# First stage of a layer-norm, attention and dequantised-FFN kernel: order of weight loads, K and V products, and the number of Q heads made there

## The edit

The load of Wkv waits for the first x block, the loads of Wq for the third. In the tile loop, the K and V product of tile t-1 is cut into pieces of 10, 10 and 12 matmuls that stand between the transpose groups of tile t, and the transpose of K follows one tile later. Q groups stand behind a tile: ten of them (heads 0 to 4) and not twenty. The 54 groups of heads 5 to 31 go into the attention stage, one head in 9 items. ScalarE takes the square root of the next tile ahead of the last copy of a tile.

```diff
-Q_BEFORE = {8 + i: [(2 + i, 0)] for i in range(8)}
-Q_AFTER = {3: [(0, 0)], 5: [(1, 0)], 7: [(0, 1), (1, 1)]}
-Q_AFTER.update({8 + i: [(2 + i, 1)] for i in range(8)})
+Q_FILL = {4: [(0, 0)], 6: [(1, 0)], 8: [(0, 1)], 9: [(1, 1)], 10: [(2, 0)], 11: [(2, 1)],
+          12: [(3, 0)], 13: [(3, 1)], 15: [(4, 0)], 16: [(4, 1)]}
+NH1 = 5
...
-QG += [(h, qc) for h in range(10, NH) for qc in range(2)]
+QG += [(h, qc) for h in range(NH1, NH) for qc in range(2)]
 QIDX = {g: i for i, g in enumerate(QG)}
-PAIR = 11
+PAIR = 9
...
-    return min((len(QG) - NQ1) * 32, 64 * p + (r * 32 // 5 if r <= 5 else 32 + (r - 5) * 32 // 6))
+    return min((len(QG) - NQ1) * 32, 64 * p + (r * 8 if r <= 4 else 32 + (r - 4) * 32 // 5))
...
             e.dma_start(out=ident[:], in_=ident_d).then_inc(ident_ld, 16)
+            e.wait_ge(ld[0], 16)
             e.dma_start(out=wkvb[:], in_=wkv_d).then_inc(wkv_ld, 16)
+            e.wait_ge(ld[2], 16)
...
             ln_stats(0)
-            for t in range(NT):
+            for t in range(NT + 1):
                 if t + 1 < NT:
                     ln_stats(t + 1)
-                if 1 <= t <= 8:
-                    kt_evict(t - 1)
-                kv_evict(t)
-                if t >= 8:
-                    kt_evict(t)
+                if t >= 2:
+                    kt_evict(t - 2)
+                if t >= 1:
+                    kv_evict(t - 1)
+            kt_evict(NT - 1)
...
+            for t in range(NT + 1):
+                if t < NT:
+                    if t >= 10:
+                        e.wait_ge(kv_ok, t - 1)
+                    for gr in range(4):
+                        if gr == 3 and t + 1 < NT:
+                            std(t + 1)
+                        e.wait_ge(tr_ok, t * 4 + gr + 1)
...
+                    if t + 1 < NT:
+                        normed(t + 1)
+                for h, qc in Q_FILL.get(t, []):
                     q_evict(h, qc)
...
-            for t in range(NT):
-                x_transposes(t)
-                if 1 <= t <= 8:
-                    k_transpose(t - 1)
-                for h, qc in Q_BEFORE.get(t, []):
+            for t in range(NT + 1):
+                if t < NT:
+                    x_transposes(t, 0)
+                    x_transposes(t, 1)
+                if t >= 2:
+                    k_transpose(t - 2)
+                if t >= 1:
+                    kv_product(t - 1, 0, 10)
+                if t < NT:
+                    x_transposes(t, 2)
+                if t >= 1:
+                    kv_product(t - 1, 10, 20)
+                if t < NT:
+                    x_transposes(t, 3)
+                if t >= 1:
+                    kv_product(t - 1, 20, 32)
+                for h, qc in Q_FILL.get(t, []):
                     for dt in range(32):
-                        q_matmul(QIDX[(h, qc)], dt)
-                kv_product(t)
-                for h, qc in Q_AFTER.get(t, []):
-                    for dt in range(32):
-                        if t >= 8 and dt == 20:
-                            k_transpose(t)
+                        if t == NT and dt == 20:
+                            k_transpose(NT - 1)
                         q_matmul(QIDX[(h, qc)], dt)
```

More of the change, by code:

```diff
@@ L84 @@
 NCH, NGR = CH0[NI], GR0[NI]
-Q_BEFORE = {8 + i: [(2 + i, 0)] for i in range(8)}
-Q_AFTER = {3: [(0, 0)], 5: [(1, 0)], 7: [(0, 1), (1, 1)]}
-Q_AFTER.update({8 + i: [(2 + i, 1)] for i in range(8)})
+Q_FILL = {4: [(0, 0)], 6: [(1, 0)], 8: [(0, 1)], 9: [(1, 1)], 10: [(2, 0)], 11: [(2, 1)],
+          12: [(3, 0)], 13: [(3, 1)], 15: [(4, 0)], 16: [(4, 1)]}
+NH1 = 5
 QG = []
-for _t in range(NT):
-    QG += Q_BEFORE.get(_t, []) + Q_AFTER.get(_t, [])
+for _t in range(NT + 1):
+    QG += Q_FILL.get(_t, [])
 NQ1 = len(QG)
-QG += [(h, qc) for h in range(10, NH) for qc in range(2)]
+QG += [(h, qc) for h in range(NH1, NH) for qc in range(2)]
 QIDX = {g: i for i, g in enumerate(QG)}
-PAIR = 11
+PAIR = 9
 QSTEPS = (len(QG) - NQ1) // 2 * PAIR
@@ L471, in scalar_program, with std @@
         def scalar_program(e):
+            def std(t):
+                b2 = t % 2
+                e.wait_ge(ln_var, t + 1)
+                e.activation(lnmv[:, b2 * 4 + 1:b2 * 4 + 2], lnmv[:, b2 * 4:b2 * 4 + 1], AF.Sqrt).then_inc(ln_std, 1)
             def normed(t):
                 s, b2 = 2 - t % 3, t % 2
-                e.wait_ge(ln_var, t + 1)
-                e.activation(lnmv[:, b2 * 4 + 1:b2 * 4 + 2], lnmv[:, b2 * 4:b2 * 4 + 1], AF.Sqrt).then_inc(ln_std, 1)
                 e.wait_ge(ln_ok, t + 1)
@@ L487, in q_evict @@
                       ATT_SCALE / SLOPES[h]).then_inc(qa_ok, 1)
+            std(0)
             normed(0)
-            for t in range(NT):
[L491 to L500, removed]
-                for h, qc in Q_BEFORE.get(t, []):
-                    q_evict(h, qc)
-                if t + 1 < NT:
-                    normed(t + 1)
-                for h, qc in Q_AFTER.get(t, []):
+            for t in range(NT + 1):
[6 more added lines that the diff above has]
+                        e.wait_ge(tr_ok, t * 4 + gr + 1)
+                        if t < 8:
+                            dst = bass.AP(xnt, (gr * 8) * 1024 + t * 128, [[32 * 1024, 128], [1024, 8], [1, 128]])
+                        else:
+                            dst = bass.AP(xnto, t % 2 * D + gr * 1024, [[2 * D, 128], [128, 8], [1, 128]])
+                        e.copy(dst, psT[:, gr % 2 * 1024:(gr % 2 + 1) * 1024].rearrange("p (i c) -> p i c", c=128)
+                               ).then_inc(xe_ok, 1)
+                    if t + 1 < NT:
+                        normed(t + 1)
+                for h, qc in Q_FILL.get(t, []):
                     q_evict(h, qc)
@@ L554, in q_matmul, with x_transposes @@
                     ins.then_inc(q_ok, 1)
-            def x_transposes(t):
-                e.wait_ge(xn_ok, t + 1)
-                if t == 0:
-                    e.wait_ge(ident_ld, 16)
[L560 to L568, removed]
+            def x_transposes(t, gr):
+                gid = t * 4 + gr
+                if gr == 0:
+                    e.wait_ge(xn_ok, t + 1)
+                if gid == 0:
+                    e.wait_ge(ident_ld, 16)
+                if gid >= 2:
+                    e.wait_ge(xe_ok, gid - 1)
+                for i in range(8):
+                    x0 = t % 2 * D + (gr * 8 + i) * 128
+                    ins = e.transpose(psT[:, gid % 2 * 1024 + i * 128:gid % 2 * 1024 + (i + 1) * 128],
+                                      xn_tm[:, x0:x0 + 128], ident[:])
+                ins.then_inc(tr_ok, 1)
             def k_transpose(t):
@@ L575, in k_transpose, with kv_product @@
                             ident[:]).then_inc(kt_ok, 1)
[L577 to L582, removed]
-                for dt in range(32):
+            def kv_product(t, d0, d1):
+                if d0 == 0:
+                    e.wait_ge(xe_ok, 4 * (t + 1))
+                    if t == 0:
+                        e.wait_ge(wkv_ld, 16)
+                    if t >= 2:
+                        e.wait_ge(ke_ok, t - 1)
+                for dt in range(d0, d1):
                     if t < 8:
@@ L589, in kv_product @@
                                    start=(dt == 0), stop=(dt == 31))
-                ins.then_inc(kv_ok, 1)
-            for t in range(NT):
-                x_transposes(t)
-                if 1 <= t <= 8:
-                    k_transpose(t - 1)
-                for h, qc in Q_BEFORE.get(t, []):
-                    for dt in range(32):
-                        q_matmul(QIDX[(h, qc)], dt)
-                kv_product(t)
-                for h, qc in Q_AFTER.get(t, []):
-                    for dt in range(32):
-                        if t >= 8 and dt == 20:
-                            k_transpose(t)
+                if d1 == 32:
+                    ins.then_inc(kv_ok, 1)
+            for t in range(NT + 1):
+                if t < NT:
+                    x_transposes(t, 0)
+                    x_transposes(t, 1)
+                if t >= 2:
+                    k_transpose(t - 2)
[10 more added lines that the diff above has]
+                for h, qc in Q_FILL.get(t, []):
+                    for dt in range(32):
+                        if t == NT and dt == 20:
+                            k_transpose(NT - 1)
                         q_matmul(QIDX[(h, qc)], dt)
@@ L608, in scores @@
                 p0 = h * 1024 + pos_of(j) * 128
-                if g % 8 == 0 and h < 10:
+                if g % 8 == 0 and h < NH1:
                     e.wait_ge(qa_ok, q_done(h))
-                if g % 8 == 0 and h >= 10:
+                if g % 8 == 0 and h >= NH1:
                     e.wait_ge(qv_ok, q_done(h) - NQ1)
```

## The computation

```python
xn = layernorm(x)                       # x: 4 x 2048 x 4096, f32
q  = (xn @ Wq).reshape(B, S, 32, 128)   # 32 heads of queries
k, v = split(xn @ Wkv, 128)             # one head of keys and values
scores = einsum('bqhd,bkd->bhqk', q, k) * 128 ** -0.5
probs  = softmax(where(causal, scores + slopes * rel, -inf))
attn   = einsum('bhqk,bkd->bqhd', probs, v).reshape(B, S, 4096)
W      = (w_q - 128) * scales           # int weights, blocks of 32 inputs
out    = x + attn @ Wo + xn @ W.T
```

## The kernel as it stood

| | |
|---|---|
| time, median of 3 runs | 1944.22 us (1943.05 to 2150.09) |
| profiled execution | 1941.27 us |
| its span (slowest core; all cores 1936.6 to 1939.7) | 1939.7 us |
| granted TensorE clock, mean, of that core | 0.994 |
| TensorE busy (matmul) | 1823.3 us, 94% |
| VectorE, ScalarE busy | 862.9 us (44%), 740.0 us (38%) |
| x block, Wq head, Wkv: median from issue to landing | 10.2, 10.3, 32.0 us |

### One profiled run, no edit

The page is one execution under the profiler, slowest core; times in us unless marked ns, Lnnn a source line. Parts: engine busy times, 40 slices in busy tenths (PEclk is TensorE's granted clock), DMA queues, the critical chain, the costliest instruction groups (busy, mean ns, idle before and its releaser), DMA issues.

```text
span 1939.7 us, 29400 instructions; the slowest of 8 cores (1936.6 to 1939.7 us)
## 1 busy us (share of the span) xinstructions
PE 1823.3 (94%) x10896; PEld 945.0 (49%) x10896; DVE 862.9 (44%) x1727; ACT 740.0 (38%) x1014; POOL 52.0 (3%) x102
## 2 busy tenths in 40 slices
PE   3689998999999999999998999999999999999999
PEld 2545554555555555555554444444444444444444
DVE  3532225777777777777776222212221222122210
ACT  3653445788888878878776000000000000000000
POOL 0000000000000000000000000000000000000000
PEclk9899999999999999999999999999999999999999
DMA  9766642212122221212122956655665566556620
GB/s 239 239 166 139 135 75 42 37 29 39 29 39 31 36 36 32 40 28 42 26 44 50 169 115 133 117 105 111 133 117 107 109 133 121 106 108 131 123 74 22
DMA packets 30523, 174.95 MB, mean 90 GB/s; under 512 B 3504, under 2 KB 7600, under 8 KB 15792
## 3 DMA queue, kind: packets, MB, share of 16 engines
q0 software_dynamic: 14112, 102.80, 33.4%
q1 hardware_dynamic: 16272, 70.26, 10.8%
HBM read 259.06 MB, written 16.78 MB: 142 GB/s over the span
## 4 chain that ended last, share of the span: by engine, by line
PE 86%; issue 4%; ACT 4%; DVE 3%; DMA 3%; DVEq 0%; ACTq 0%; POOLq 0%; SPq 0%
PE psE L692 23%; PE psE L658 23%; PE psQ L550 17%; PE psV L653 6%; PE psT L635 6%; PE psS L621 5%; PE psV L550 3%; PE psKV L588 2%; DMA xblk<-x 2%; ACT pt L526 1%; DVE sb L400 1%; ACT xnt L499 1%; ACT xn_tm L479 1%; DMA wqs<-wq 1%; DVE qat L383 1%
## 5 line engine op out<-in xcount | busy, mean ns | idle before, releaser
L658 PE MATMUL psE<-xnt,wit 128*128 128x512 bf16 x2048 | 449.5, 379 | 0.5 <-DVE wit L426 0.5
L692 PE MATMUL psE<-qat,wot 128*128 128x512 bf16 x2048 | 447.1, 379 | 0.0
L550 PE MATMUL psQ<-xnt,wqs 128*128 128x512 bf16 x1728 | 415.3, 380 | 13.8 <-DVE qat L383 11.9
L515 ACT ACTIVATE pb<-sb,mx 128x2048 bf16<-128x2048 f32 (+7 forms) x256 | 323.4, 1263 | 35.2 <-DVE mx L400 34.2
L526 ACT COPY pt<-psT 128x1024 bf16<-128x1024 bf16 (+5 forms) x384 | 293.4, 801 | 113.0 <-PE psT L635 112.4
L692 PEld LDWEIGHTS psE<-qat,wot 128*128 128x128 bf16 x2048 | 200.7, 98 | 241.3
L658 PEld LDWEIGHTS psE<-xnt,wit 128*128 128x128 bf16 x2048 | 199.4, 98 | 239.1 <-issue 0.7
L400 DVE CUSTOM_DVE_ANT_0 sb<-psS,rel_s 128x1024 f32<-128x1024 f32 (+3 forms) x256 | 261.4, 1021 | 96.2 <-PE psS L621 69.2
L453 DVE SCALAR_TENSOR_TENSOR wit<-wit,sct 128x4096 bf16<-128x4096 bf16 x31 | 137.2, 4425 | 335.3 <-DMA wit<-wqi 335.3
L550 PEld LDWEIGHTS psQ<-xnt,wqs 128*128 128x128 bf16 x1728 | 158.4, 98 | 162.9 <-issue 18.7
L635 PE MATMUL psT<-ident_s,pb 128*128 128x128 bf16 x2304 | 175.9, 219 | 27.2 <-ACT pt L526 26.5
(11 more groups left out here) (44 smaller groups left out, 606.9 us busy)
## 6 DMA issues: line engine op xcount, KB each, us to landing
xblk<-x SPq DMA_DIRECT2D x16, 2048.0 KB, 10.2
wqs<-wq POOLq DMA_DIRECT2D x32, 1024.0 KB, 10.3
wit<-wqi POOLq DMA_DIRECT2D x32, 1024.0 KB, 11.6
wot<-wo POOLq DMA_DIRECT2D x32, 1024.0 KB, 18.8
xo<-xT SPq DMA_DIRECT2D x32, 512.0 KB, 18.5
out<-xo SPq DMA_DIRECT2D x32, 512.0 KB, 14.5
wkvb<-wkv POOLq DMA_DIRECT2D x1, 2048.0 KB, 32.0
sct<-scales SPq DMA_DIRECT2D x32, 64.0 KB, 16.8
```

Source lines behind the costliest of these rows:

```text
L515: e.activation(p_slice(g, n), s_slice(g, 0, n), AF.Exp, bias=mx[:, g % 4 * 2 + k:g % 4 * 2 + k + 1], scale=-1.0, accum_out=sm[:, g % 4:g % ...
L550: ins = e.matmul(q_bank(i)[:], wqs[:, w0:w0 + 128], xnt[:, dt * 1024 + qc * 512:dt * 1024 + (qc + 1) * 512], start=(dt == 0), stop=(dt == 31))
L658: return e.matmul(e_bank(ob, half), wit[ob % 3][:, dt * 128:(dt + 1) * 128], xnt[:, dt * 1024 + half * 512:dt * 1024 + (half + 1) * 512], ...
L692: ins = e.matmul(e_bank(ob, half), wot[ob % 4][:, h * 128:(h + 1) * 128], qat[:, h * 1024 + half * 512:h * 1024 + (half + 1) * 512], start ...
```

## Timing with the edit

The edit saved 1.4% of the run time.

| | before | after |
|---|---|---|
| time, median | 1943.63 us | 1915.79 us |
| ratio, 95% interval | | 0.9857 (0.9835 to 0.988) |
| span of the profiled execution, slowest core | 1939.7 us | 1914.1 us |
| first scores of TensorE | 306.0 us | 230.6 us |
| first block of the last stage | 1064.8 us | 1039.1 us |

In some executions of every kernel here the cores of one half of the chip had a lower granted clock and took longer (at most 2150.1 us before, 1951.4 us after); the ratio leaves them out. The kernel became 1.4% faster, 28 us by the medians and 25.6 us by the spans. The first stage lost 75.4 us, of which 69.1 us are the ten Q groups that moved, so its own gain is 6.3 us. The attention stage took on those 69.1 us of matmuls and became only 49.7 us longer: 19.4 us were won there.

The account below looks back on a forecast made before the run. The prediction took TensorE to bound the kernel as a whole, so only its idle time could be won: 1944 - 13 (first stage) - 5 (attention) = 1926 us, 8 in 10 between 1906 and 1941 us.

Parts of the forecast that it names:

- Both signs: Whole kernel: a gain of 13 us in the first stage and of 5 us net in the attention stage.
- the two terms: First stage ends at 224 us, a gain of 13 us; attention stage gains 5 us net.
- That only idle time of TensorE can be won: Whole kernel: TensorE bounds it and no matmul is removed, so the change can win only TensorE's idle time.
- the moved groups must be set off: Ten Q groups, 69 us, move from first stage to attention and cost nearly their full time there.
- The 73 us of idle time: First stage, to first scores at 306.2 us: TensorE's work sums to 233 us, so about 73 us are idle.
- The first stage, forecast with 13 us of its own gain: First stage: its end at 68 + 119 + 27 + 10 = 224 us, against 237 us without any other gain.
- the start of the fifth tile: First stage: fifth tile starts at about 68 us, since the later weights still share the queues' bandwidth.
- the nine tiles with a Q group: First stage: 2.4 + 3.5 + 6.9 plus some waiting, 13.2 us a tile, nine of them 119 us.
- The attention stage, forecast to cost nearly full price less 5 us: Attention: TensorE busy 380.6 of 400 us; more filler hides ScalarE's copies, ten more evictions count against it, 5 us net.
- The path to a slower time: x starves for five tiles, first stage ends at 235 us, attention pays 80 us for the 69: 1953 us.
- stalls at the single Q bank: Attention, slower case: stalls at each eviction lengthen every item beyond its matmuls, 80 us paid for the 69.

## Afterwards

### Why the prediction was right, and where its sum was not

The forecast was 1926 us, 18 us faster, with 1906 to 1941 us as the range; 1915.8 us was measured. Both signs were right and the range held the time, but the two terms were mis-sized, each in its own direction: the first stage by 7 us too much, attention by 14 us too little. That the sum came within 10 us is in part luck.

**That only idle time of TensorE can be won, and that the moved groups must be set off.** Right. Ten Q groups are 69.1 us of matmuls. The first stage ended 75.4 us sooner, attention became 49.7 us longer, and the last stage stayed at 875 us. The 73 us of idle time that the prediction counted in the first stage were less: TensorE was busy 241.7 of 306.1 us, so 64 us were idle. The sum had put each K and V product at 3.49 us, 56 us in all; TensorE was busy with them for 65.9 us, since some ran at the lower clock.

**The first stage, forecast with 13 us of its own gain; 6.3 measured.** Its end was put at 224 us and came at 230.6. Of the 6.6 us, 3.6 are the start of the fifth tile (71.6 us, not 68), and 2.4 are the nine tiles with a Q group, put at 13.2 us each: five took 12.24 us and four about 15.1. The four are those that follow a stretch in which TensorE waited for normalising; they begin at the lower clock (mean granted clock 0.74 in the 20 us with the first of them). The price of these waits on the clock, 2.8 us for each of the four, was not in the sum; that the other five were 1 us shorter than put hid part of it. The Trainium skill ("TensorE: Matmul & The Clock Gate", Part 1, "HAM oscillation") describes that kind of loss, TensorE starting each burst slowly after a wait; this trace agrees, with 16 transposes in 1.86 us after a wait and in 0.89 us without.

**The attention stage, forecast to cost nearly full price less 5 us; 19.4 us were won.** This is the main cause of the gain, and the term that the prediction mis-sized most. The prediction read "TensorE is busy 380.6 of 400 us" as "what is added costs its time". But an item of attention (one head by one row tile) is also a ring of scores, minimum, exponent, transposes and copies over three engines, with a length of its own. Before the change an item took 2.90 us with 5.8 filler matmuls in it; after, 3.11 us with 7.1. The 1.3 matmuls more are 0.28 us of work and cost 0.21. When only the pace was changed, so that the last 58 items had half a matmul each (1984.8 us in all), these still took 2.93 us with a granted clock of 0.88 in most of them, and 2.74 us on a core whose clock was at 1.00. So 5.2 matmuls, 1.1 us of work, made an item of the kernel before only 0.16 us longer than one with almost no filler. In that kernel the ring, 2.74 us at most, and TensorE's own work, 2.75 us an item, were about equally long, and matmuls added to that still fall in part into TensorE's waits. These waits fell from 46 to 31 us in the stage, most of it the wait of the transposes for ScalarE's copies (26.5 to 11.3); the other 4 of the 19.4 us are not placed by these rows. In every run the pace of the filler and its amount per item changed together, so that the amount alone does it is argued, not shown.

**That each half can be taken alone.** With the heads moved alone the answer depends on where the remaining Q stands. With Q behind the product of K and V, the kernel took 1945.9 us, nothing won: a tile then had 4.6 us of transposes and gaps, and the product after it took 5.3 us and not 3.5. With Q between the transposes and the product, and the transpose of K one tile later, it took 1924.4 us. That is 18 of the 28 us, with the old loop and the old order of loads. The rebuilt loop and the later weights alone, with ten heads in the first stage, took 1932.1 us, 12 us less than before. The two parts overlap little here: 18 + 12 is near 28 (by the spans 18.5 + 9.5 against 25.6).

**What the parts of the rebuild are worth in the changed kernel.** Fetching the weights at once costs 4.5 us (1920.3 us). Putting the product behind the transposes and not between them costs 3.7 us by the medians (1919.5 us) and 1.5 us by the spans. The earlier square root and the product's lag of one tile were not tried by themselves.

**The path to a slower time** was put at 1953 us, by x blocks that still starve and stalls at the single Q bank. The starving is there (the fifth tile starts at 71.6 us, before the change at 79.6 us with one Q group of 6.9 us done by then) but no worse than before. The stalls did not come: TensorE waited 12.8 us for the bank with 54 groups, 11.9 us with 44.

### What to carry to other kernels

A stage in which one engine is busy 95% of the time may still have a ring through several engines that is as long as its work. What an added independent matmul costs there is measured by the length of an item at two amounts of filler and the same granted clock, not by the busy share. Where filler is taken out of a stage, look at which gap it stood in: ten groups fewer gave nothing with the rest behind the wrong instruction, and 18 us with the rest in the gap. And count, for each wait left on TensorE, the slow start behind it.

### What the runs showed of the hardware that was not expected

- The clock fell under light work as well as in full idleness. With Q behind the product, in the tiles with 4.6 us of transposes and short gaps between the dense pieces (the longest 1.35 us), the stretches had a granted clock of 0.91 and lower, and 32 products took 5.32 us. In the tiles with 3.3 us of the same, closed by a Q group, it stayed at 1.00 and they took 3.49 us. The fall did not come in every tile: with Q behind the product, the products of three other tiles of the same core took 3.65 us.
- Cores of one execution differed in this: with Q behind the product, the cores' clocks from 130 to 230 us were between 0.72 and 1.00, and their first scores came between 254.0 and 271.2 us. In the kernel before they came between 301.6 and 306.8 us.
- The x blocks and the weights of the two queues slowed each other: the fifth block's statistics started at 62.1 to 65.0 us on the eight cores with the weights asked for at once and at 57.6 to 59.5 us with them held back.
- The clock counts in a ring too, though TensorE is far from full there: with almost no filler and TensorE busy some 70% of the time, an attention item took 2.95 us at a mean clock of 0.93 and 2.74 us at 1.00.
